# Extra table multiplications on TensorE in four of its waits, in an 8-core attention and gated-MLP kernel

## The chip, the cores and the metric

One Trainium2 chip, all 8 of its cores. Each core takes one of the 8 sequences of the batch and runs the same program on it; the cores exchange nothing. The time is the device time of the slowest core in microseconds (us), as the median of several runs. The 8 cores sit on two dies, cores 0 to 3 and cores 4 to 7.

## The reference

For each sequence `x` (256 tokens x 1024 features) and its context `ctx` of the same shape:

```
x = x + tanh(g_xattn) * autocorrelation(layernorm(x), ctx, ctx)
x = x + tanh(g_ffn)   * ffn(layernorm(x))
```

- `autocorrelation` splits the 1024 features into 8 heads. Per feature it correlates the normalised `x` with `ctx` over the 256 positions through a Fourier transform, takes the 11 largest lags of each feature with a softmax over them, and adds up copies of `ctx` that are shifted by these lags (clamped at the last position) and weighted.
- `ffn` is an RMS norm, a rounding of each token to 8-bit levels (scale: largest absolute value over 127), the gate and up products with weights of 2752 x 1024 that are rounded row by row in the same way, `silu(gate) * up`, a second rounding per token, and the down product with the rounded 1024 x 2752 weights.

All weights come in as f32, so each core loads them, finds each row's largest value, rounds, and transposes them itself.

## The kernel before, in words

Each engine runs a program written out by hand in `program`; the order of the work on an engine is the order of its calls, and engines meet at semaphores. A unit is a piece of weights: units 0 to 21 are 128 rows each of gate and up (`NI` = 22, the last one half), units 22 to 29 are 128 rows each of down. For each unit SP (the DMA queue) loads it, VectorE (DVE) finds the row maxima (L844, L850), GpSimd (POOL) rounds it (L546, L547, L551, L555; ScalarE takes the rest of a down unit, L673), TensorE (PE) transposes it block by block into one of 4 PSUM slots (L1175, L1182), and ScalarE (ACT) copies the slot to SBUF as bf16 (L647). On every engine the function `weights(end)` does this work up to unit `end`; the calls of it are laid between the other steps. A load waits until the unit that lay in its place has been transposed.

The other products of PE go to four PSUM banks in turn, in the order of the list `WORK`. `use(name)` waits until the previous content of the bank has been read (`bank_free`), and `filled` signals that the new content is there (`bank_full`).

The steps of PE in order, with h the half of the features:
- `spectra(0)` (L1189): Fourier transforms of keys and queries of half 0 with the table `const[:, C_FWD:C_FWDS]`, f32; `weights(1)`; `correlations(0)` (L1215); `spectra(1)`, `weights(3)`, `held(1)` (L1189).
- DVE meanwhile takes the largest lags of half 0 from the correlation: `largest(0)` (L893 to L906) with the semaphores `top16_done` and `taken16_done`, `keep(0)` (L913) with `mask_done`. ACT then scales the four heads (L723, `weights_done`). PE waits for that in `weight_transposes(0)` (L1224), and then does `weight_spectra(0)` (L1231), correlations of half 1, the aggregates (L1240, L1243, L1247, L1248), and the transposes of units up to 10 (`Q_AFTER` = 11).
- Between attention and MLP stands a chain over tokens: DVE's `residual` (L937), norms, `amx` (L996) and scales (L1005 to L1015), with POOL's powers (L618, L623) in it, and then ACT's rounding of the tokens (L775). Its semaphores are `var2_done`, `rstd2_done`, `mean_sq_eps_done`, `token_max_done`, `round_scale_done`, `tokens_rounded`. PE waits for the last of them at L1280, transposes the tokens, broadcasts the token scales (`s`, L1284, a 128x256 f32 product), and then alternates `gate_up(i)` (L1298) with `weights`.
- After the last `gate_up`, the hidden values are rounded per token: DVE's maxima (L1069, L1078), PE's transposes of them (`mx`, L1318), DVE's scales (L1083 to L1091, `hidden_inverse_done` at L1089 and `hidden_diag_done` at L1091), PE's broadcast (`rb`, L1322, 128x256 f32), DVE's rounding in six parts (L1101, L1106, `hidden_rounded`). The down products (L1330) follow part by part, with the last `weights` between them, and DVE scales and adds the result (L1110, L1117).

Of the kernel before, what the change touches and what calls it, by code (L numbers as in the profile page):

```python
# [17 lines left out]
P = 128  # L18
B, L, D, I = 8, 2 * P, 1024, 2752
HALF = D // 2  # L20
HEADS = HALF // P
# [37 lines left out]
C_FWD = 0  # L59
C_FWDS = 2 * P  # L60
# [47 lines left out]
def rows(i):  # L108

    return P if i < NI - 1 else LAST  # L110


def tiles_of(u):

    if u < NI - 1:
        return [(0, NK), (NK, 2 * NK)]
    if u == NI - 1:
        return [(0, NK)]
    return [(a, min(a + NK, NI)) for a in range(0, NI, NK)]
# [36 lines left out]
def work_use(*name):  # L156

    at = WORK.index(name)
    return at % WORK_BANKS, sum(WORK[n] is not None for n in range(at % WORK_BANKS, at, WORK_BANKS))
# [14 lines left out]
def split(u):  # L174

    return WD_SPLIT if u < UNITS - 1 else LAST_SPLIT


def rounded_before(u):

    return 2 * u if u < NI else 2 * NI - 1 + u - NI


def program(nc, io, out):
    ctx = ExitStack()
    with ctx:
        def sb(name, shape, dt=F32):
            return ctx.enter_context(nc.sbuf_tensor(name, shape, dt))

        def sem(name):  # L190
            return ctx.enter_context(nc.semaphore(name))


        const = sb("const", [P, C_END])
# [23 lines left out]
        veps, rstd, nmr, veps2, rstd2, rr2, ms, ms2, r2, a, amx, smax, s, rs, sc = col[:15]  # L218
# [118 lines left out]
        top16_done = sem("top16_done")  # L337
        pad_done = sem("pad_done")
        taken16_done = sem("taken16_done")
        exp_done = sem("exp_done")  # L340
        mask_done = sem("mask_done")
# [8 lines left out]
        var2_done = sem("var2_done")  # L350
        rstd2_done = sem("rstd2_done")
        centred_done = sem("centred_done")
        token_max_done = sem("token_max_done")
        rstd2_sq_done = sem("rstd2_sq_done")
        mean_sq_done = sem("mean_sq_done")
        mean_sq_eps_done = sem("mean_sq_eps_done")
# [5 lines left out]
        round_scale_done = sem("round_scale_done")  # L362
# [12 lines left out]
        hidden_inverse_done = sem("hidden_inverse_done")  # L375
# [11 lines left out]
        def table(first, j):  # L387
            return const[:, first + j * P:first + (j + 1) * P]
# [5 lines left out]
        def low(ap):  # L394

            return ap.bitcast(F16).rearrange("p (n two) -> p n two", two=2)[:, :, 0]

        def raw_gu(u):

            at, n = SLOT_OF[u] % 4 * 2 * D, 2 if u < NI - 1 else 1  # L400
            room = raw if SLOT_OF[u] < 4 else more_raw
            return room[:, at:at + n * D].rearrange("p (g d) -> p g d", g=n)
# [3 lines left out]
        def raw_wd(j):  # L406
            room = WD_ROOM[j]
            if room == 0:
                return q2_room[:, 0:I]
            if room == 1:  # L410
                return U_room[:, 0:I]
            if room > 4:
                at = (room - 5) * I
                return wT_room[:, at:at + I]
            at = (room - 2) * I
            return raw[:, at:at + I]
# [729 lines left out]
        def _(pe):  # L1146
            done = [0]

            def use(*name):
                b, n = work_use(*name)  # L1150
                if n:
                    pe.wait_ge(bank_free[b], n)
                return work[:, b, :]

            def filled(mm, *name):
                mm.then_inc(bank_full[work_use(*name)[0]], 1)

            def slot(u, n):
                at = transposed_before(u, n)
                if at >= T_SLOTS:  # L1160

                    pe.wait_ge(slot_free, at - T_SLOTS + 1)
                return slots[:, at % T_SLOTS]

            def weights(end):

                for u in range(done[0], end):
                    for n, (b0, b1) in enumerate(tiles_of(u)):
                        dst = slot(u, n)
                        for blk in range(b0, b1):  # L1170
                            if u < NI:
                                if blk == b0:
                                    pe.wait_ge(rounded_by_pool, rounded_before(u) + n + 1)
                                src = raw_gu(u)[:, n, (blk - b0) * P:(blk - b0 + 1) * P]
                                mm = pe.transpose(dst[:, blk - b0, :], low(src), ident16[:, :])  # L1175
                            else:
                                if blk == 0:
                                    pe.wait_ge(rounded_by_pool, rounded_before(u) + 1)
                                if blk == split(u) // P:
                                    pe.wait_ge(rest_rounded, u - NI + 1)  # L1180
                                r = rows(blk)
                                mm = pe.transpose(dst[0:r, blk - b0, :], low(raw_wd(u - NI)[:, blk * P:blk * P + r]),  # L1182
                                                  ident16[:, :])
                        mm.then_inc(slot_full, 1)
                done[0] = max(end, done[0])

            def spectrum(name, first, src, h):
                for i in range(2):
                    filled(pe.matmul(use(name, h, i), table(first, i), src[:, i, :], start=True, stop=True), name, h, i)  # L1189

            def spectra(h):

                pe.wait_ge(fold_done[h], 2)
                spectrum("k", C_FWD, kf, h)
                if h == 0:
                    pe.wait_ge(swapped_table_done, 2)
                    spectrum("ks", C_FWDS, kf, h)
                else:
                    held(0)
                pe.wait_ge(fold_done[h], 4)  # L1200
                spectrum("q", C_FWD, qf, h)

            def held(h):

                pe.wait_ge(held_table_in, 16)
                last = ck[:, 1, h * HALF:(h + 1) * HALF].unsqueeze(1).broadcast_to([P, 2, HALF])
                spectrum("u", C_FWDU, last, h)
# [11 lines left out]
            def weight_transposes(h):  # L1219
                pe.wait_ge(weights_done, HEADS * (h + 1))  # L1220
                for half in range(2):
                    bank = use("wt", h, half)
                    for n in range(HEADS):
                        mm = pe.transpose(bank[:, n * P:(n + 1) * P], W[:, n, half * P:(half + 1) * P], ident)  # L1224
                    filled(mm, "wt", h, half)

            def weight_spectra(h):
                for i in range(4):
                    if i % 2 == 0:
                        wait_emptied(pe, "wt", h, i // 2)  # L1230
                    filled(pe.matmul(use("wf", h, i), table(C_FWD, i % 2), WT[:, i // 2, :], start=True, stop=True),  # L1231
                           "wf", h, i)

            def aggregate(h, t):

                bank = use("agg", h, t)
                if t == 0:
                    pe.wait_ge(weighted_done, 2 * (h + 1))
                    for j in range(4):
                        pe.matmul(bank, agg_table(j), S1[h][:, j // 2, j % 2, :], start=(j == 0), stop=False)  # L1240
                    pe.wait_ge(key_prod_done, 2 * (h + 1))
                    for j in range(4):
                        mm = pe.matmul(bank, agg_table(j), KS[h][:, j // 2, j % 2, :], start=False, stop=(j == 3))  # L1243
                else:
                    pe.wait_ge(held_prod_done, 2 * (h + 1))
                    for j in range(4):
                        pe.matmul(bank, agg_table(j), US[h][:, j // 2, j % 2, :], start=(j == 0), stop=False)  # L1247
                    mm = pe.matmul(bank, const[:, C_SUM:C_SUM + P], S1[h][:, 1, 0, :], start=False, stop=True)  # L1248
                filled(mm, "agg", h, t)

            pe.wait_ge(fwd_in, 16)
            spectra(0)
            pe.wait_ge(const_in, 32)
            pe.wait_ge(ident_done, 1)
            weights(1)
# [1 line left out]
            spectra(1)  # L1257
            weights(3)
            held(1)
            weight_transposes(0)  # L1260
            weight_spectra(0)
            weights(4)
# [9 lines left out]
            aggregate(1, 0)  # L1272
            aggregate(1, 1)
            weights(Q_AFTER)
            pe.wait_ge(set_up, 2)
            for t in range(NT):
                dst = slot("q", t)
# [37 lines left out]
            bank = use("mx")  # L1315
# [2 lines left out]
                mm = pe.transpose(bank[:, t * P:(t + 1) * P], mx[:, t * P:(t + 1) * P], ident)  # L1318
            filled(mm, "mx")
            weights(NI + 2 * ABREAST)  # L1320
            pe.wait_ge(hidden_diag_done, 2)
            filled(pe.matmul(use("rb")[:, 0:L], ones[:, :], dg2[:, :, :], start=True, stop=True), "rb")  # L1322

# [13 lines left out]
                pe.wait_ge(slot_free, transposed_before(u, len(tiles_of(u)) - 1) + 1)  # L1337

            weights(NI + 2 * ABREAST)

            for n, (t, i0, i1) in enumerate(ROUNDED):
                if n in WEIGHTS_AT:
# [49 lines left out]
```

## Time and profile before

| | |
|---|---|
| median of 3 runs | 213.56 us (212.77 to 214.2) |
| the profiled execution | 211.18 us, span of the slowest core 209.4 us |
| span of the cores | 193.8 to 209.4 us |
| PE busy | 179.7 us (86% of the span) |
| DVE, ACT, POOL busy | 157.7, 117.5, 125.5 us |
| chain that ended last, by engine | PE 66%, DVE 12%, ACT 8%, DMA 7%, POOL 2% |
| DMA | 39.74 MB, mean 190 GB/s |

The page shows core 7, the slowest. Times in rows are in us from the start of the span. A row of a timeline merges neighbouring instructions of one line and ends with the idle time before it and what released the engine. One f32 product on PE appears as two MATMUL instructions. PEclk is the TensorE clock that was granted, as a share of its full 2.4 GHz; 0.50 is the lower level of 1.2 GHz.

### The profile page before, as it was taken

The page shows a single profiled execution, that of the slowest core. Times are in us where ns is not written, and L with a number is a line of the kernel's source. Part 1 is how long each engine was busy: PE and PEld are TensorE (multiplying, and loading weights), DVE is VectorE, ACT ScalarE, POOL GpSimd, SP SyncE. Part 2 cuts the span into 40 slices and gives each one's busy share as a digit, 9 for nine tenths or more (in the row PEclk, how much of TensorE's full clock was granted, in tenths as well). Part 3 has the DMA queues.
Part 4 walks back from the last instruction along what each step waited for, and adds up shares of the span by engine and source line. Part 5 has one row for each costly group of instructions (what it writes and reads, how often), then busy time and mean ns, then how long its engine had stood idle before and what let it go on. Part 6 is the DMA issues. An engine that isn't in the chain of part 4 may idle for free.

```text
span 209.4 us, 3357 instructions; the slowest of 8 cores (193.8 to 209.4 us)
## 1 busy us (share of the span) xinstructions
PE 179.7 (86%) x1250; PEld 128.5 (61%) x1250; DVE 157.7 (75%) x229; ACT 117.5 (56%) x181; POOL 125.5 (60%) x159
## 2 busy tenths in 40 slices
PE   0654998299999989990798999999999987999993
PEld 0212945249645454460687888888888765777672
DVE  0679599996798765998976686799789758998032
ACT  2243548572263491046955989677885795362730
POOL 1015998299980489978699999975858300018300
PEclk9999698568888888888578888888888886789999
DMA  5996985933572629999999955970680070000302
GB/s 140 303 305 176 355 270 151 294 102 92 171 223 76 244 49 322 311 280 337 358 304 331 334 229 191 351 268 0 198 340 4 2 274 0 0 3 0 103 31 70
DMA packets 8098, 39.74 MB, mean 190 GB/s; under 512 B 1299, under 2 KB 2580, under 8 KB 4370
## 3 DMA queue, kind: packets, MB, share of 16 engines
q1 hardware_dynamic: 7922, 39.00, 57.0%
q10 hardware_dynamic: 160, 0.52, 1.0%
q8 instruction: 10, 0.16, 0.3%
q14 instruction: 6, 0.05, 0.1%
HBM read 36.90 MB, written 1.05 MB: 181 GB/s over the span
## 4 chain that ended last, share of the span: by engine, by line
PE 66%; DVE 12%; ACT 8%; DMA 7%; POOL 2%; issue 2%; SPq 1%; DVEq 0%; ACTq 0%; POOLq 0%
PE work L1298 21%; PE work L1330 11%; PE slots L1175 8%; PE work L1231 5%; PE work L1215 5%; DMA raw<-in_wgu 4%; PE slots L1182 4%; DMA xl<-in_x 3%; ACT region L647 3%; PE work L1189 3%; DVE am L844 2%; PE work L1247 2%; PE work L1240 2%; PE work L1243 2%; DVE region L913 2%
## 5 line engine op out<-in xcount | busy, mean ns | idle before, releaser
L844 DVE TENSOR_REDUCE am<-raw 128x2 f32<-128x2048 f32 (+1 forms) x19 | 45.4, 2390 | 5.6 <-DMA raw<-in_wgu 5.1
L647 ACT ACTIVATE wT<-slots 128x1024 bf16<-128x1024 f16 x43 | 40.8, 1028 | 13.3 <-PE slots L1175 13.3
L1298 PE MATMUL work<-region,wT 128*128 128x256 bf16 (+1 forms) x352 | 48.2, 305 | 0.0
L1298 PEld LDWEIGHTS work<-region,wT 128*128 128x128 bf16 (+1 forms) x352 | 37.9, 109 | 7.5 <-issue 0.3
L551 POOL TENSOR_SCALAR raw<-raw,rw 128x1024 f32<-128x1024 f32 x32 | 36.5, 1152 | 1.5
L546 POOL TENSOR_SCALAR rw<-ram 128x2 f32<-128x2 f32 (+1 forms) x30 | 6.7, 223 | 42.6 <-DVE ram L850 41.0
L647 ACT ACTIVATE region<-slots 128x1024 bf16<-128x1024 f16 (+1 forms) x26 | 22.7, 958 | 9.3 <-PE slots L1182 9.3
L1330 PE MATMUL work<-region 128*128 128x256 bf16 (+1 forms) x176 | 23.6, 292 | 1.3 <-DVE region L1106 1.3
L1189 PE MATMUL work<-region,const 128*128 128x512 f32 x28 | 15.4, 696 | 9.5 <-DVE region L861 9.5
L1175 PEld LDWEIGHTS slots<-ident,raw 128*128 128x128 f16 x256 | 18.2, 110 | 7.9 <-issue 6.9
L1330 PEld LDWEIGHTS work<-region 128*128 128x128 bf16 (+1 forms) x176 | 17.5, 103 | 7.7 <-issue 2.4
L1175 PE MATMUL slots<-ident,raw 128*128 128x128 f16 x256 | 19.7, 242 | 2.8 <-POOL raw L551 2.8
L844 DVE TENSOR_REDUCE am<-region 128x2 f32<-128x2048 f32 (+2 forms) x9 | 21.6, 2396 | 0.0
L685 ACT ACTIVATE region<-work 128x512 f32<-128x512 f32 x20 | 11.5, 596 | 14.6 <-PE work L1189 6.6
L796 ACT ACTIVATE region<-region,ws 128x256 f32<-128x256 f32 (+1 forms) x22 | 11.0, 501 | 15.2 <-DVE region L1029 14.9
L631 POOL TENSOR_TENSOR region<-region 128x256 f32<-128x256 f32 x20 | 14.6, 740 | 4.7 <-ACT region L800 4.6
L1189 PEld LDWEIGHTS work<-region,const 128*128 128x128 f32 x28 | 5.8, 224 | 16.6 <-issue 12.5
L1029 DVE TENSOR_TENSOR region<-work,region 128x512 f32<-128x512 f32 x10 | 6.9, 690 | 11.2 <-PE work L1298 11.2
L551 POOL TENSOR_SCALAR region<-region,rw 128x1024 f32<-128x1024 f32 x11 | 12.2, 1119 | 0.6
L588 POOL TENSOR_TENSOR region<-region 128x1024 f32<-128x1024 f32 x4 | 9.4, 2362 | 3.5 <-ACT region L685 3.5
L1110 DVE SCALAR_TENSOR_TENSOR region<-work,cols,const 128x256 f32<-128x256 f32 x8 | 3.6, 478 | 10.0 <-PE work L1330 9.8
L1231 PE MATMUL work<-region,const 128*128 128x512 f32 x16 | 10.0, 785 | 0.2 <-ACT region L685 0.2
(125 smaller groups left out, 293.7 us busy)
## 6 DMA issues: line engine op xcount, KB each, us to landing
raw<-in_wgu SPq DMA_DIRECT2D x16, 1024.0 KB, 9.2
region<-in_wgu SPq DMA_DIRECT2D x5, 1024.0 KB, 14.0
region<-in_wd SPq DMA_DIRECT2D x3, 1376.0 KB, 11.1
raw<-in_wd SPq DMA_DIRECT2D x3, 1376.0 KB, 8.4
wT<-in_wd SPq DMA_DIRECT2D x2, 1376.0 KB, 9.9
region<-in_ctx SPq DMA_DIRECT2D x2, 512.0 KB, 9.2
xl<-in_x SPq DMA_DIRECT2D x4, 256.0 KB, 6.9
out<-xl SPq DMA_DIRECT2D x3, 256.0 KB, 2.2
```

Of the source, the lines that this page charges most:

```text
L551: pool.tensor_scalar(raw_gu(u)[:, g, :], raw_gu(u)[:, g, :], rw[:, u, g:g + 1], LOW_MAGIC, ALU.mult, ALU.add).then_inc(rounded_by_pool, 1)
L631: pool.tensor_tensor(hidden_unit(i), hidden_unit(i), gs[p % 2][:, i % 2, :], ALU.mult).then_inc(hidden_done, 1)
L647: act.activation(out_ap, src, ACT.Copy, bias=-HALF_MAGIC).then_inc(slot_free, 1)
L685: act.activation(out_ap, full(act, *name), ACT.Copy).then_inc(freed(*name), 1)
L796: act.activation(t, t, ACT.Silu, scale=ws[0:n, i, 0:1]).then_inc(silu_done, 1)
L844: dve.tensor_reduce(am[:, u, 0:n], src, AX_X, ALU.max, apply_absolute_value=True).then_inc(row_max_done, 1)
L1175: mm = pe.transpose(dst[:, blk - b0, :], low(src), ident16[:, :])
L1189: filled(pe.matmul(use(name, h, i), table(first, i), src[:, i, :], start=True, stop=True), name, h, i)
L1215: mm = pe.matmul(bank[:, n, :], PT[:, kind, eo, n * P:(n + 1) * P], table(C_INV, 2 * kind + eo), start=(kind == 0), stop=(kind == 1))
L1231: filled(pe.matmul(use("wf", h, i), table(C_FWD, i % 2), WT[:, i // 2, :], start=True, stop=True), "wf", h, i)
L1298: mm = pe.matmul(bank[0:n, g * L:(g + 1) * L], w, qT[:, k, :], start=(k == 0), stop=(k == NK - 1))
L1330: mm = pe.matmul(work[:, b, t * 2 * P:(t + 1) * 2 * P], q2_pairs[0:n, i // 2, t * P:(t + 1) * P, i % 2], wdT[0:n, at:at + 2, i, :], start= ...
```

## The change

A new function of the TensorE program multiplies a table of the kernel by itself into a PSUM bank, a 128x256 f32 product. Nothing reads the result: the next real product to that bank starts it anew. Four places call it, 26 products in all: 4 after `spectra(0)`; 9 after `held(1)`, behind waits for events of DVE's selection; 10 after the transposes of unit 10, two behind each of five events of the token chain; 1 before the `rb` product behind `hidden_inverse_done`, and 2 after it.

```diff
@@ the program of TensorE
+            def keep_busy(bank, times):
+
+                for _ in range(times):
+                    pe.matmul(bank[:, 0:2 * P], table(C_FWD, 0), const[:, C_FWD:C_FWDS], start=True, stop=True)
+
@@
             pe.wait_ge(fwd_in, 16)
             spectra(0)
+            keep_busy(use("corr", 0, 1), 4)
             pe.wait_ge(const_in, 32)
@@
             held(1)
+            bank = use("wt", 0, 0)
+            pe.wait_ge(top16_done, HEADS)
+            keep_busy(bank, 1)
+            for event in (taken16_done, mask_done):
+                for n in range(HEADS):
+                    pe.wait_ge(event, n + 1)
+                    keep_busy(bank, 1)
             weight_transposes(0)
@@
             weights(Q_AFTER)
+            bank = use("s")
+            for event, n in ((var2_done, 2), (rstd2_done, 1), (mean_sq_eps_done, 1), (token_max_done, 2), (round_scale_done, 1)):
+                pe.wait_ge(event, n)
+                keep_busy(bank, 2)
             pe.wait_ge(set_up, 2)
@@
             weights(NI + 2 * ABREAST)
+            pe.wait_ge(hidden_inverse_done, 1)
+            keep_busy(use("rb"), 1)
             pe.wait_ge(hidden_diag_done, 2)
@@
             weights(NI + 2 * ABREAST)
+            keep_busy(use("down", 0), 2)
 
```

## Rows read from the trace of the kernel before

**Rows 1.** TensorE clock of core 7 in 40 slices of its span, in tenths.

```profile
PEclk9999698568888888888578888888888886789999
```

**Rows 2.** Span of a core and the mean of its granted TensorE clock.

```profile
core 1: 209.2 us, clock 0.825
core 2: 196.3 us, clock 0.948
```

**Rows 3.** Windows of core 7: length, busy PE, PEld, DVE, ACT, POOL, PEclk, DMA, GB/s.

```profile
17.20:19.50 2.30, 0.00 (x0) 0.01 (x1) 2.25 (x4) 0.61 (x2) 1.72 (x4) 1.00 0.68 146
21.20:24.60 3.40, 3.40 (x18) 3.40 (x18) 1.38 (x2) 2.07 (x4) 3.40 (x4) 0.50 1.04 383
35.90:38.20 2.30, 0.00 (x0) 0.00 (x0) 2.30 (x7) 0.00 (x0) 1.26 (x1) 0.81 0.67 182
40.50:45.10 4.60, 4.60 (x12) 2.82 (x13) 4.53 (x5) 4.10 (x7) 3.50 (x7) 0.50 0.63 192
94.70:99.70 5.00, 0.00 (x0) 0.00 (x0) 4.19 (x12) 3.39 (x5) 4.33 (x7) 0.81 0.97 326
100.50:106.50 6.00, 5.97 (x49) 5.37 (x49) 5.90 (x7) 5.65 (x9) 4.34 (x8) 0.50 0.98 340
174.80:178.20 3.40, 3.40 (x28) 2.95 (x26) 3.33 (x5) 1.14 (x3) 0.00 (x0) 0.50 0.00 0
191.00:206.00 15.00, 14.81 (x139) 11.32 (x136) 5.07 (x10) 6.07 (x8) 4.45 (x4) 1.00 0.18 62
```

**Rows 4.** Chain that ended last, core 7, pieces in order: start, us, what.

```profile
42.46 5.38 PE work L1231 x8
63.80 4.27 PE work L1247 x8
70.39 4.49 PE work L1231 x8
77.01 8.32 DMA raw<-in_wgu
106.81 4.21 PE work L1298 x32
```

**Rows 5.** Timeline of PE, core 7.

```profile
40.49 1.97 PE L1224 MATMUL work<-const,region 128*128 128x128 f32 x8 [4.59 <-ACT region L723]
172.42 0.81 PE L1322 MATMUL work<-region,ones 128*128 128x256 f32 x2
174.55 1.77 PE L1330 MATMUL work<-region 128*128 128x256 bf16 x8 [1.32 <-DVE region L1106]
```

**Rows 6.** Timeline of DVE, core 7.

```profile
24.98 2.29 DVE L844 TENSOR_REDUCE am<-raw 128x2 f32<-128x2048 f32 x1 [2.37 <-DMA raw<-in_wgu]
27.39 0.69 DVE L883 TENSOR_TENSOR region<-work,region 128x512 f32<-128x512 f32 x1
170.98 0.17 DVE L1089 RECIPROCAL cols<-cols 128x2 f32<-128x2 f32 x1
```

**Rows 7.** Core 5: a window (columns as in Rows 3) and a row of PE's timeline.

```profile
21.20:24.60 3.40, 3.40 (x33) 3.40 (x33) 2.12 (x3) 2.52 (x4) 3.32 (x3) 1.00 1.05 412
...
40.06 1.97 PE L1224 MATMUL work<-const,region 128*128 128x128 f32 x8 [5.43 <-ACT region L723]
```

**Rows 8.** Chain that ended last, core 5, at two places.

```profile
72.19 9.13 DMA raw<-in_wgu
...
97.31 1.01 PE slots L1280 x8
```

**Rows 9.** Timeline of POOL, core 7.

```profile
102.34 2.22 POOL L551 TENSOR_SCALAR region<-region,rw 128x1024 f32<-128x1024 f32 x2
```

**Rows 10.** Waits of DVE between 100 and 170 us, core 7: total, times, longest.

```profile
DVE region L1029 <- PE work L1298: 11.2, 8, 2.7
```

**Rows 11.** Windows of core 0, columns as in Rows 3.

```profile
101.50:104.60 3.10, 3.10 (x32) 3.10 (x31) 3.03 (x5) 2.75 (x5) 2.84 (x5) 0.50 0.83 291
104.70:108.00 3.30, 3.30 (x28) 2.74 (x27) 1.99 (x2) 0.88 (x1) 3.04 (x5) 0.81 0.80 279
```

## The prediction

> **What bounds the kernel now.** I read the row of granted clocks over the span first [rows 1]. In core 7 it stands at 9 or 8 tenths, except for four dips to between 5 and 7. The spans of the cores come second: core 1, with 209.2 us nearly as slow as core 7, has a mean clock of 0.825, core 2 has 0.948 and is 13 us shorter [rows 2]. So the clock of PE sets the time, above all in the second half, where the chain of waits runs through PE. Third come windows around the dips [rows 3]. Each dip has the same form. PE idles (17.2 to 19.5, 35.9 to 40.5, 94.7 to 100.5, 173.2 to 174.5 us), the clock falls to 0.50, its lower level of 1.2 GHz, late in the wait or just after it, and PE then works at that level with full busy time: 3.4 us, 4.6 us, 6.0 us and 3.4 us. I call these places 1 to 4; the change puts its products exactly there. Outside them the clock is 1.00 or 0.81.
>
> **What the products cost.** At 0.81, four f32 products of 512 columns take 4.27 us in a stream [L1247, rows 4], so one of 256 columns takes 4.27/8 = 0.53 us. Standing alone, one of the new shape takes up to 0.81 us with its end [L1322, rows 5]. In a burst I take 0.53; at 0.50 it is 0.53 x 0.81/0.50 = 0.87 us, at 1.00 0.43 us. No place adds a DMA or touches the queues of SP and POOL; what stands behind the new waits on PE waited already for something later, except in place 4.
>
> **What the clock gives back.** Work at 0.50 that would run at 0.81 saves 1 - 0.50/0.8125 = 0.385 of its time; against 1.00 it saves half.
>
> *Place 1.* Four products at 1.00 take 1.7 us and lie in an idle time of 2.3 us [rows 3]. The bank is that of the swapped keys, which ACT emptied at the same time as the others, before the wait. Their cover is POOL's rounding of unit 0; were it gone, they would cost 1.7 us. If the clock holds, PE saves 0.5 x 3.4 = 1.7 us in `correlations(0)`. But DVE, whose selection follows, does not wait for PE there: it is held by a load until 24.98, does the maxima of unit 2, and takes the correlation at 27.39 without an idle time [rows 6]. Core 5 had no dip at this place, and its PE goes on behind place 2 at 40.06, only 0.4 us sooner than core 7's [rows 7, 5]. Bounds: 0 to 0.9 us (POOL's products of half 1 could start that much sooner, since they wait for PE's queries). I take 0.
>
> *Place 2.* The nine products need 9 x 0.53 = 4.7 us at 0.81, against a wait of 4.59 us [rows 5]. The last stands behind the last `mask_done`, and after that DVE's reciprocal and four scalings on ACT (L723) follow before PE can go on. So an overrun is between 0 and 0.2 us, and if place 1 makes PE arrive earlier, it is nothing. Behind the wait, 4.6 us run at 0.50 [rows 3]; 0.385 of that is 1.77 us. A lower bound is given by the same eight instructions of L1231 in the other half, 5.38 us against 4.49 us at 0.81 [rows 4]: 0.9 us. ACT's copies between transposes and spectra don't get faster, so I take 1.4 us. Not all of it arrives. Further on, the chain goes through a load that starts when PE has transposed, 77.01 in core 7 and 72.19 in core 5 [rows 4, 8]. Core 5 is 4.8 us ahead there, and 3.2 us ahead at L1280 (97.31 against 100.5 [rows 8, 3]), as its load takes 9.13 us against 8.32. Two thirds of 1.4 leave 1.0 us. Bounds 0.6 and 1.8.
>
> *Place 3.* Ten products, two per event, take 5.3 us at 0.81 in a wait of 5.8 us. They start at 94.7 behind an event that has come; the last pair waits for the round scale, 99.2, and ends at 100.3, before PE goes on at 100.5. Overrun 0 to 0.2 us; I take 0. The 6.0 us behind it [rows 3] would save 0.385 x 6.0 = 2.3 us. But the transposes of unit 12, the last in front of `gate_up(0)`, need POOL's rounding, which ends at 102.34 + 2.22 = 104.56 [rows 9]. One tile of eight transposes follows, 0.6 us, so `gate_up(0)` cannot start before 105.2, and it starts at 106.81 [rows 4]. I take 1.6 us. From there on DVE waits for PE, 11.2 us in 8 waits [rows 10], so PE sets the pace and the gain is carried to the tail.
>
> *Place 4.* The product before `rb` lies on the path. `hidden_inverse_done` is there at 171.15 [L1089, rows 6], while PE reaches this point only at 172.42 behind transposes that wait for ACT; `rb`, DVE's rounding and the down products all shift by 0.53 us (0.81 as upper bound). The two products after `rb` take 1.06 us in a wait of 1.32 us [rows 5] and cost nothing. If the clock holds, 3.4 us at 0.50 save 1.3 us. Net +0.8 us gained, between -0.8 and +1.3.
>
> **The sum.** Core 7 gains 0 + 1.0 + 1.6 + 0.8 = 3.4 us, and 209.4 becomes 206.0. Core 1 is at 209.2 [rows 2] and was at the lower level for a shorter time behind place 2; I estimate 0.8 + 1.1 + 0.8 = 2.7 for it, so 206.5 sets the span: 2.9 us less. The profiled execution took 211.18 us (1.8 us around the span) and would take 208.3. It lies 2.4 us under the median of the runs; the gain being the same there, 213.56 becomes 210.7. I say **210.6 us**. The forecast's own range is 208.0 to 212.3: all upper bounds together give 5.6 us less, all lower ones (0, 0.6, 1.1, -0.5) 1.2 us less. A measurement of this kernel can tell about 1% from no change, 2.1 us.
>
> **A rule against part of it.** In core 0 the clock rose at 104.6 after 3.1 us at 0.50 in which PE did nothing but the 32 transposes of L1175 [rows 11]: transposes do lift the clock in this trace. The Trainium skill (TensorE: Matmul & The Clock Gate, Part 4) says that transposes don't count as PE activity in the way that products do. By that rule places 1 and 4, where transposes fill most of the time around the products, would still dip: place 4 would then only cost its 0.5 us, and the sum would be 0 + 1.0 + 1.6 - 0.5 = 2.1 us, so 211.5 us. The row of core 0 speaks against the rule.
>
> **Rivals.**
> - *The gain is eaten by the shared limit of the clock.* Core 7 ran at 0.81 for most of its span [rows 1], the mean of core 2 is far above that [rows 2], and core 7 returned to 1.00 for its last 15.0 us [rows 3]. If denser PE work keeps all cores at 0.81 to the end, these 14.8 busy us take 1/0.8125, 3.4 us more, and if it begins before 30 us, up to 0.5 us more. The gain of 2.9 becomes a loss of 0.5 to 1.0: 214.3 us. The Trainium skill (TensorE: Matmul & The Clock Gate, Part 1) describes a peak-current limiter that takes a die to 13/16 of the clock once three of its cores run dense products; the 0.81 of the trace agrees with the number. For: the products add 13 us of PE work per core. Against: 26 products in 209 us are little beside 180 busy us, and the runs at 213.56 may well hold this state already. Chance 0.13.
> - *Slower: the products don't hold the clock, and run late at the lower level.* If the clock falls as now, then in place 2 four products are through by 38.2, and five at 0.87 end at 42.5 instead of 40.5: 2.0 us. Place 3 overruns by 0.3 us, place 4 pays 0.5 for the first and 0.4 for the overrun of the pair. That is 3.2 us with no gain: 216.8 us. It decides at one point: whether such products count as work for the clock. Against it: after place 2 the clock rose at 45.1 behind f32 products of the same kind (L1231). Chance 0.06.
> - *By the rule on transposes*, worked out above: 211.5 us. Chance 0.11.
> - *The gain is hidden anyway.* Loads or POOL's rounding set the pace between 75 and 130 us more than I think, and only place 4 is left: 213 us. Against: PE is the releaser in DVE's waits [rows 10]. Chance 0.08.
> - The forecast: 0.62.
>
> **How the numbers follow.** The time is that of the forecast, 210.6. The range takes its own and reaches over the rule on transposes, the hidden gain and the milder half of the limiter: 208.0 to 214.2. Faster by over 1% (under 211.4): 0.85 of the forecast and half of the transposes' case, 0.53 + 0.05 = 0.58, and a little of the others: 0.60. Slower by over 1% (over 215.7): the late products and the worst of the limiter, 0.08. The rest, 0.32, is within 1%.
>
> **What would show it.** In the changed kernel's clock row, the dips at places 2 and 3 must be gone in the slow cores; L1231 of half 0 must take 4.5 us instead of 5.38, and L1280 to the start of L1298 4.7 us instead of 6.3. In place 1 a dip may go with no effect on when DVE starts L883. In place 4, L1322 must start 0.5 us later after L1089 than before, with the first L1330 at 1.1 us instead of 1.77. It is wrong if a slow core's clock falls in the presence of the products, if L1224 waits for a late product and no longer for ACT, if core 7 no longer returns to 1.00 at the end, or if the start of L1280 doesn't move although L1231 gets faster.

## The result and the profile after

The changed kernel takes 209.81 us (median of 6 runs, 208.45 to 210.79), the kernel before 213.05 us beside it. The ratio is 0.984, with a 95% interval of 0.981 to 0.987: 3.2 us less, clear of the 1% that a measurement can tell. Here and in e5 to e8, a ratio with its interval comes from those executions alone in which the two dies had like spans and clocks, and so can differ a little from that of the medians. The profiled execution took 209.40 us, with a span of 207.6 us on its slowest core, now core 6.

The row of granted clocks over the span of core 6, in tenths, and the first lines of the page:

```profile
span 207.6 us, 3464 instructions; the slowest of 8 cores (203.0 to 207.6 us)
PE 189.5 (91%) x1302; PEld 135.1 (65%) x1302; DVE 158.9 (77%) x229; ACT 117.3 (56%) x181; POOL 126.2 (61%) x159
PEclk9996998888888888888888888888888888889999
```

Of the four dips of [rows 1] none is left in core 6. The one 6 stands in the fourth slice, before place 1: it belongs to a wait that the change doesn't touch (e11 below). PE has 52 more MATMULs, two for each of the 26 products. The windows of core 6 (length, busy PE, PEld, DVE, ACT, POOL, PEclk, DMA share, GB/s) that answer to those of core 7 in [rows 3]:

```profile
36.80:41.50 4.70, 4.70 (x19) 3.77 (x17) 4.67 (x10) 1.72 (x5) 1.41 (x1) 0.81 0.77 246
41.50:45.10 3.60, 3.43 (x13) 2.01 (x13) 3.53 (x5) 3.60 (x6) 2.66 (x4) 0.81 0.63 262
95.00:101.00 6.00, 5.64 (x20) 4.01 (x20) 5.19 (x12) 3.46 (x5) 5.16 (x7) 0.81 1.00 332
101.00:106.00 5.00, 4.36 (x53) 3.78 (x53) 4.93 (x5) 5.00 (x8) 3.27 (x7) 0.81 0.93 308
174.20:178.20 4.00, 3.97 (x40) 3.40 (x41) 3.90 (x6) 2.19 (x3) 0.00 (x0) 0.81 0.02 4
188.50:204.00 15.50, 15.31 (x143) 11.87 (x141) 6.88 (x12) 6.83 (x11) 5.81 (x6) 1.00 0.17 58
```

The waits of places 2 and 3 are filled (4.70 of 4.70 us, 5.64 of 6.00 us), and the work behind them runs at 0.81 and no longer at 0.50. The timeline of PE in core 6, in the changed kernel's lines (`keep_busy` is L1190, the spectra of the weights L1236, the token transposes L1297, `gate_up` L1315, `rb` L1341, the down products L1349):

```profile
36.78 4.90 PE L1190 MATMUL work<-const 128*128 128x256 f32 x18
41.54 1.27 PE L1229 MATMUL work<-const,region 128*128 128x128 f32 x8
42.98 4.49 PE L1236 MATMUL work<-region,const 128*128 128x512 f32 x8 [0.17 <-ACT region L685]
...
96.56 4.57 PE L1190 MATMUL work<-const 128*128 128x256 f32 x16 [0.36 <-POOL cols L618]
101.06 0.69 PE L1297 MATMUL slots<-ident,region 128*128 128x128 f16 x8
...
105.27 0.69 PE L1175 MATMUL slots<-ident,region 128*128 128x128 f16 x8 [0.29 <-POOL region L551]
105.78 4.38 PE L1315 MATMUL work<-region,wT 128*128 128x256 bf16 x32
...
171.57 0.82 PE L1190 MATMUL work<-const 128*128 128x256 f32 x2
172.21 0.70 PE L1341 MATMUL work<-region,ones 128*128 128x256 f32 x2
172.73 1.23 PE L1190 MATMUL work<-const 128*128 128x256 f32 x4
174.23 1.23 PE L1349 MATMUL work<-region 128*128 128x256 bf16 x8 [0.27 <-DVE region L1106]
```

The eight instructions of the spectra take 4.49 us against 5.38 [rows 4]. The nine products of place 2 take 4.9 us and end just as L1229 can start (in cores 1 and 7 L1229 starts 0.1 us later than ACT would let it); those of place 3 end in time for L1297. In front of `gate_up(0)` PE now waits 0.29 us for POOL's rounding, which is what is late next. The first down products take 1.23 us against 1.77 [rows 5]; the product in front of `rb` stands alone on the path.

Not every core looks like this. The row of PE's timeline and the window are those of core 5: there PE waited 1.51 us for the first event of place 3, and the clock was at 0.50 from 90.6 to 94.0 us, over the products themselves:

```profile
90.78 6.74 PE L1190 MATMUL work<-const 128*128 128x256 f32 x20 [1.51 <-DVE cols L990]
```

```profile
90.60:93.90 3.30, 3.12 (x7) 2.36 (x8) 2.63 (x6) 0.77 (x1) 2.69 (x4) 0.50 0.97 335
```

The ten products take 6.74 us there and L1297 starts 0.4 us late, but `gate_up(0)` still waits for POOL, so nothing is lost.

The spans of the cores tell a second thing. Cores 2 and 3, at 196.3 and 193.8 us in the kernel before, are slower now:

```profile
core 1: 207.5 us, clock 0.840
core 2: 204.2 us, clock 0.863
core 3: 206.6 us, clock 0.861
core 6: 207.6 us, clock 0.848
```

**Where the clock fell.** The traces of all 8 cores in the 14 profiled executions of this study (112 core traces) can be counted. The table says in how many cores the granted clock fell to 0.50 at a place (starting between 36 and 48 us, between 84 and 107 us, and from 155 us to shortly behind `rb`), with and without the products there; place 3 leaves out e12, which doubles them.

| place | without its products | with them |
|---|---|---|
| 2 | 40 of 40 | 0 of 72 |
| 3 | 32 of 32 | 22 of 72 |
| 4 | 26 of 40 | 4 of 72 |

Of the 22 falls at place 3, 17 are in cores that were never at 0.81, 5 in cores that were at 0.81 by then, and none in the 18 cores that were at 0.81 early (such a core was the slowest in 8 of the 14 executions). In those 5 PE had waited 1.5 us for the first event of the place, in the other cores at 0.81 no more than 0.6 us; one core of e12 waited 1.5 us and did not fall. All 4 falls at place 4 are in cores that were never at 0.81. At place 1, 46 of 72 cores without its products fell between 18.4 and 25 us and none of the 40 with them; 10 of these 40 had fallen at 15 to 17 us, before the products.

**Where the time went, stage by stage.** Some stages repeat closely: `gate_up(0)` to `rb` took 65.77 to 65.82 us in all 40 cores at 0.81 without the product in front of `rb`. So stages tell more than medians of whole runs. The table takes the same 112 core traces and sorts them by the core's clock: *early*, at 0.81 from 20 to 32 us on; *late*, at 0.81 from 56 to 80 us on; *none*, never at 0.81. "With" and "without" say whether the kernel had the products of that place, in whatever form; the stages that reach L1280 or `gate_up(0)` leave out e12. Means in us, the number of cores in brackets.

| stage | cores | without | with |
|---|---|---|---|
| place 2: first transpose of weights (L1224) to the end of the second correlations | early | 12.67 (10) | 11.28 (18) |
| | late | 11.30 (14) | 9.67 (26) |
| | none | 11.62 (16) | 9.67 (28) |
| from the same start to the token transposes (L1280) | early | 60.05 (10) | 58.70 (18) |
| | late | 55.42 (8) | 55.19 (26) |
| | none | 55.43 (14) | 55.08 (28) |
| place 3: L1280 to `gate_up(0)` | early | 5.75 (10) | 4.72 (18) |
| | late | 5.64 (8) | 4.59 (26) |
| | none | 5.37 (14) | 4.47 (28) |
| the product in front of `rb`: `gate_up(0)` to `rb` | early, late | 65.78 (40) | 66.42 (28) |
| `rb` to the first down product | early, late | 2.13 (40) | 2.02 (28) |
| the pair behind `rb`: first down product to the end | early | 33.79 (12) | 33.13 (16) |
| | late | 36.93 (12) | 35.97 (28) |

For an early core, as cores 1 and 7 of the kernel before are, this sums to 1.35 + 1.03 - 0.64 + 0.11 + 0.66 = 2.5 us, for a late one to 0.23 + 1.05 - 0.64 + 0.11 + 0.96 = 1.7 us. In whole runs it was 3.2 us (first measurement) and 2.3 us (e5). Not every mean is sharp. Drawing the early cores anew gives 95% intervals of 0.7 to 2.0 us for the 1.35, of 0.75 to 1.3 us for the 1.03 and of 0.1 to 1.2 us for the 0.66, so the sum and the whole runs agree within what they can tell. The sum starts at L1224 and holds nothing of what comes before.

### The profile page after: what moved, and what is told of

Same layout as the page of the kernel before. It is cut to its first block, busy times and chain, and to the rows that moved or that the text cites. A ratio compares the mean times of both kernels' runs of the same rounds, so it can differ in the third digit from the quotient of the medians.

```text
span 207.6 us, 3464 instructions; the slowest of 8 cores (203.0 to 207.6 us)
## 1 busy us (share of the span) xinstructions
PE 189.5 (91%) x1302; PEld 135.1 (65%) x1302; DVE 158.9 (77%) x229; ACT 117.3 (56%) x181; POOL 126.2 (61%) x159
## 3 DMA queue, kind: packets, MB, share of 16 engines
HBM read 36.90 MB, written 1.05 MB: 183 GB/s over the span
## 4 chain that ended last, share of the span: by engine, by line
PE 58%; DVE 18%; DMA 8%; ACT 7%; issue 3%; POOL 2%; SPq 1%; DVEq 0%; ACTq 0%; POOLq 0%
PE work L1315 21%; PE work L1349 11%; PE slots L1175 6%; DVE am L844 4%; PE work L1236 4%; DMA xl<-in_x 4%; DMA raw<-in_wgu 4%; PE slots L1182 3%; ACT region L647 3%; PE work L1220 2%; PE work L1252 2%; PE work L1245 2%; PE work L1248 2%; PE work L1194 2%; DVE region L913 2%
## 5 line engine op out<-in xcount | busy, mean ns | idle before, releaser
L647 ACT ACTIVATE wT<-slots 128x1024 bf16<-128x1024 f16 x43 | 40.8, 1028 | 14.5 <-PE slots L1175 14.5
L1315 PE MATMUL work<-region,wT 128*128 128x256 bf16 (+1 forms) x352 | 48.2, 306 | 0.0
L1315 PEld LDWEIGHTS work<-region,wT 128*128 128x128 bf16 (+1 forms) x352 | 38.0, 110 | 7.4 <-issue 0.3
L551 POOL TENSOR_SCALAR raw<-raw,rw 128x1024 f32<-128x1024 f32 x32 | 37.3, 1176 | 1.5
L1194 PE MATMUL work<-region,const 128*128 128x512 f32 x28 | 18.4, 814 | 10.4 <-DVE region L861 10.4
L1349 PE MATMUL work<-region 128*128 128x256 bf16 (+1 forms) x176 | 22.9, 287 | 0.3 <-DVE region L1106 0.3
L1349 PEld LDWEIGHTS work<-region 128*128 128x128 bf16 (+1 forms) x176 | 17.3, 102 | 6.3 <-issue 2.3
L1175 PEld LDWEIGHTS slots<-ident,raw 128*128 128x128 f16 x256 | 17.7, 108 | 4.3 <-issue 3.4
L1194 PEld LDWEIGHTS work<-region,const 128*128 128x128 f32 x28 | 6.6, 255 | 18.9 <-DMA const<-in_const 8.1
L1175 PE MATMUL slots<-ident,raw 128*128 128x128 f16 x256 | 18.8, 238 | 0.0
L1190 PE MATMUL work<-const 128*128 128x256 f32 x52 | 14.7, 435 | 0.9 <-DVE cols L990 0.6
L1190 PEld LDWEIGHTS work<-const 128*128 128x128 f32 x52 | 11.0, 219 | 5.0 <-issue 2.3
```

Of the source, the lines that this page charges most:

```text
L551: pool.tensor_scalar(raw_gu(u)[:, g, :], raw_gu(u)[:, g, :], rw[:, u, g:g + 1], LOW_MAGIC, ALU.mult, ALU.add).then_inc(rounded_by_pool, 1)
L647: act.activation(out_ap, src, ACT.Copy, bias=-HALF_MAGIC).then_inc(slot_free, 1)
L1190: pe.matmul(bank[:, 0:2 * P], table(C_FWD, 0), const[:, C_FWD:C_FWDS], start=True, stop=True)
L1315: mm = pe.matmul(bank[0:n, g * L:(g + 1) * L], w, qT[:, k, :], start=(k == 0), stop=(k == NK - 1))
L1349: mm = pe.matmul(work[:, b, t * 2 * P:(t + 1) * 2 * P], q2_pairs[0:n, i // 2, t * P:(t + 1) * P, i % 2], wdT[0:n, at:at + 2, i, :], start= ...
```

## Experiments

Theory: the products hold the granted clock, and the gain is what the work behind each wait then saves, less what lies on the path. Rivals: the gain is hidden by the loads; the products only delay; the shared limit of the clock takes it back. The ratios of e1 to e4 and e9 to e12 are those of medians; with the 6 to 11 executions on each side their 95% intervals, from drawing the executions anew, are about 0.5 to 1% to either side, and those of e1 to e4 all hold 1.000. So single runs decide little below 1%, and the stages decide.

**e1: place 1 alone.** 4 of the 26 products.

```diff
             spectra(0)
+            keep_busy(use("corr", 0, 1), 4)
```

> Only the four products after spectra(0) (place 1). Theory (the clock is the whole effect, and it pays only where the next engine waits for PE): the dip at 19 to 24 us goes in some cores, DVE's start of L883 stays within 0.3 us of the kernel before, the time stays within 0.5 us of before (ratio 0.998 to 1.002). Rival (every us at the lower level is worth its saving): PE saves 1.7 us, ratio 0.992.

Measured: 211.68 us against 211.39, ratio 1.001. PE and DVE of core 4, which is an early core:

```profile
17.15 1.89 PE L1190 MATMUL work<-const 128*128 128x256 f32 x8
21.20 4.51 PE L1220 MATMUL work<-const,region 128*128 128x128 f32 x32
24.36 2.29 DVE L844 TENSOR_REDUCE am<-raw 128x2 f32<-128x2048 f32 x1 [1.60 <-DMA raw<-in_wgu]
26.77 0.69 DVE L883 TENSOR_TENSOR region<-work,region 128x512 f32<-128x512 f32 x1
```

No core of this execution fell to 0.50 between 19 and 24 us. The correlations take 4.51 us here, where core 7 needed 5.42 us before, and DVE still waits for a load (1.60 us) and starts L883 behind its maxima. The products hold the clock and gain nothing that shows: the time of L1224, the end of the next wait, is 40.5 to 40.8 us on average without place 1 and 40.5 to 41.1 with it. Early cores start L1224 0.4 us later with place 1 (-0.2 to 0.9), so a small cost isn't excluded.

**e2: place 2 alone.** The 9 products behind `held(1)`.

> Only the nine products behind held(1) (place 2). Theory: the dip behind 38 us goes in all cores, weight_spectra(0) takes 4.5 us instead of 5.4, a third of 1.4 us is lost in the load at 77 us, 1.0 us less in all: ratio 0.995 (0.992 to 0.998). Rival (the gain is hidden by the loads): ratio 1.000 with L1280 starting when it did before. Rival (late products): ratio 1.005 or more.

Measured: 211.04 us against 211.39, ratio 0.998; by means 1.000 (0.995 to 1.005), so the whole runs show no gain. The clock held at place 2 in all 8 cores, and over all kernels with the place the stage to the end of the correlations is 1.4 us shorter in early cores. But core 0 of this run (never at 0.81) and core 3 of the kernel before (the same) show where that goes:

```profile
40.26 1.09 PE L1229 MATMUL work<-const,region 128*128 128x128 f32 x8 [1.00 <-ACT region L723]
41.70 3.70 PE L1236 MATMUL work<-region,const 128*128 128x512 f32 x8 [0.35 <-ACT region L685]
...
59.05 0.61 PE L1175 MATMUL slots<-ident,raw 128*128 128x128 f16 x8 [0.49 <-POOL raw L551]
...
94.59 2.05 PE L1292 MATMUL slots<-ident,region 128*128 128x128 f16 x16 [6.03 <-ACT region L775]
```

```profile
40.50 1.97 PE L1224 MATMUL work<-const,region 128*128 128x128 f32 x8 [5.24 <-ACT region L723]
42.30 4.86 PE L1231 MATMUL work<-region,const 128*128 128x512 f32 x8
...
94.38 2.05 PE L1280 MATMUL slots<-ident,region 128*128 128x128 f16 x16 [5.43 <-ACT region L775]
```

Both reach the token transposes at nearly the same time, although the spectra take 3.70 us in one and 4.86 in the other: at 1.00, PE waits for rounded weights later on. Over all cores that were still at 1.00 there, 0.3 us of the 1.7 to 1.9 us arrive at L1280 (-0.3 to 1.0). In early cores 1.35 of 1.39 us arrive on average (60.05 to 58.70), with an interval of 0.7 to 2.0 us. So the rival "hidden by the loads" holds in cores at 1.00, and for the most part not in early ones.

**e3: place 3 alone.** The 10 products of the token chain.

> Only the ten products in the chain over tokens (place 3). Theory: L1280 starts when it did, from there to the first gate_up 4.7 us instead of 6.3, the largest part of the gain: 1.2 to 1.6 us less, ratio 0.993 (0.991 to 0.996). Rival (POOL's rounding hides it): ratio 0.998 or more.

Measured: 210.34 us against 211.39, ratio 0.995. Core 7:

```profile
97.87 4.57 PE L1190 MATMUL work<-const 128*128 128x256 f32 x16 [0.35 <-POOL cols L618]
102.38 0.69 PE L1289 MATMUL slots<-ident,region 128*128 128x128 f16 x8
...
106.59 0.68 PE L1175 MATMUL slots<-ident,region 128*128 128x128 f16 x8 [0.29 <-POOL region L551]
107.10 4.37 PE L1307 MATMUL work<-region,wT 128*128 128x256 bf16 x32
```

From L1289 to `gate_up(0)` 4.72 us, as expected, and POOL is the releaser in front of it. Without the products the same stage took 5.0 to 6.2 us in early cores, more the longer the clock stayed at 0.50 behind L1280. So the place gives 1.0 us on average, and against the 6.14 us of core 7 in the kernel before 1.4 us. In core 5 of this run the clock fell to 0.50 at 94.4 us, with the products under way since 92.1; L1289 came 1.1 us late, and by the 4.72 us of the other cores `gate_up(0)` was late by 0.15 us.

**e4: place 4 alone**, the product before `rb` and the two after it.

> Only the product before rb and the two after it (place 4). Theory: 0.5 us paid before rb, 1.3 us given back where the clock fell before, net 0.8 us less, ratio 0.996 (0.993 to 1.000). Rival (the first product lies in a wait anyway, nothing is paid): ratio 0.994. Rival (clock falls anyway): ratio 1.002.

Measured: 210.32 us against 211.39, ratio 0.995. All its cores at 0.81 have 66.43 us to `rb`, 2.02 behind it and 35.9 to 36.0 to the end. Against the 65.78 and 2.13 us without them, 0.54 us is paid (0.65 - 0.11), and up to 1.0 us comes back.

**e5: the changed kernel again**, beside which e6 to e8 are read.

> The changed kernel as it is, with all four places, beside which the others of this call are read. Theory: ratio to the kernel before 0.984 as first measured (0.980 to 0.988). On the shared limit of the clock, theory A (the products bring more cores to 0.81): all 8 cores are at 0.81 from some point on in nearly every execution, where the kernel before leaves two to six cores at 1.00. Theory B (which cores are limited has nothing to do with the change): the count of cores at 0.81 is that of the kernel before.

Measured: 209.13 us against 211.41, 0.989 by the medians; ratio 0.9865 (0.978 to 0.995). Three of the six executions had all 8 cores at 0.81 and three only 2 to 4, so theory A holds in half of them.

**e6: all places without the product before `rb`.**

```diff
-            pe.wait_ge(hidden_inverse_done, 1)
-            keep_busy(use("rb"), 1)
```

> All places, but without the one product before rb (place 4); the two after it stay. Theory (it lies on the path and costs 0.5 us, and the other two hold the clock without it): 0.5 us less than all four places. Rival (it is needed, the clock of some slow core falls at 172 to 178 us without it): 1.3 - 0.5 = 0.8 us more than all four places. Second rival (hidden): no difference.

Measured: 208.39 us against 211.41, ratio 0.985 (0.976 to 0.993), 0.7 us below e5, a difference that whole runs don't settle. Core 1:

```profile
167.42 0.81 PE L1339 MATMUL work<-region,ones 128*128 128x256 f32 x2
168.06 1.22 PE L1190 MATMUL work<-const 128*128 128x256 f32 x4
169.56 1.23 PE L1347 MATMUL work<-region 128*128 128x256 bf16 x8 [0.27 <-DVE region L1106]
```

`gate_up(0)` to `rb` is back at 65.78 us in all six cores at 0.81, and the first down products still take 1.23 us: the pair alone held the clock. The product before `rb` costs 0.54 us and gives cores at 0.81 nothing that these runs show. All 4 falls at place 4 with the pair in place came without it (4 of 16 cores at 1.00, against 0 of 12 with it), but such cores don't set the time.

**e7: products of a constant tile.** Each product as two 128x128 products of ones by ones, and a wait for the tile of ones (`set_up`) in front of each group.

```diff
+                pe.wait_ge(set_up, 2)
                 for _ in range(times):
-                    pe.matmul(bank[:, 0:2 * P], table(C_FWD, 0), const[:, C_FWD:C_FWDS], start=True, stop=True)
+                    for half in range(2):
+                        pe.matmul(bank[:, half * P:(half + 1) * P], ones[:, :], ones[:, :], start=True, stop=True)
```

> The same 26 products in shape and place, each as two 128x128 products of the constant tile of ones by itself. Theory A (the products' power brings cores to 0.81): with operands that never change, fewer cores at 0.81 than with the tables, a shorter span of the median core; the clock holds at places 2 to 4 as before, ratio 0.980. Theory B (the limit comes from the kernel's own work, run sooner and denser): the same count of cores at 0.81, and the time of the changed kernel, ratio 0.984. Rival (constant operands don't count as work for the clock): the dips are back, ratio 1.00.

Measured: 209.03 us against 211.41, the time of e5; ratio 0.986 (0.968 to 1.003). In the four cores at 0.81 the clock held at places 2 to 4 as with the tables, so the products need no varied data for that. (Two cores at 1.00 fell at place 3, as with the tables.) Cores at 0.81 in an execution: 5.0 on average, 5.7 in e5, 4.5 in the kernel before; between these, with 6 and 8 executions, nothing is settled.

**e8: transposes in place of products**, place 1 left out.

```diff
-                    pe.matmul(bank[:, 0:2 * P], table(C_FWD, 0), const[:, C_FWD:C_FWDS], start=True, stop=True)
+                    for part in range(4):
+                        pe.transpose(bank[:, part * P:(part + 1) * P], table(C_FWD, 0), ident)
```

> Places 2 to 4 with four 128x128 f32 transposes of a table in the place of each product, place 1 left out. Theory (transposes count for the clock): no dips at places 2 to 4, ratio 0.984 to 0.988. Rival (they do not): the clock falls at 38 and 99 us as before, the late transposes at the lower level delay the first work behind places 2 and 3, ratio 1.00 to 1.02.

Measured: 208.29 us against 211.41, ratio 0.981 (0.971 to 0.991). Core 0, windows (columns as above) and PE:

```profile
36.00:40.50 4.50, 3.40 (x30) 2.93 (x27) 4.47 (x10) 1.69 (x5) 1.24 (x1) 1.00 0.92 299
90.00:95.70 5.70, 5.28 (x39) 4.64 (x37) 4.89 (x12) 2.92 (x4) 4.84 (x7) 0.81 0.99 333
168.00:171.00 3.00, 2.73 (x30) 2.28 (x29) 2.90 (x6) 1.14 (x3) 0.00 (x0) 0.81 0.02 5
```

```profile
35.09 4.46 PE L1191 MATMUL work<-const 128*128 128x128 f32 x36
...
91.23 4.50 PE L1191 MATMUL work<-const 128*128 128x128 f32 x32 [0.42 <-POOL cols L618]
```

In the four cores at 0.81 transposes hold the clock as products do, and every stage has the value of the products within 0.1 us (9.66, 4.72, 66.36, 35.95 us). Two cores at 1.00 fell at place 3, which happens with products too.

**e9, e10, e11: what the single places suggest.** e9 has places 2 and 3 and only the pair of place 4; e10 is e9 with transposes; e11 is e9 with four products more in the wait before the first query spectra:

```diff
+                if h == 0:
+                    keep_busy(use("q", 0, 0), 4)
                 pe.wait_ge(fold_done[h], 4)
                 spectrum("q", C_FWD, qf, h)
```

> Places 2 and 3 as in the change, and of place 4 only the two products after rb; no place 1. From what the single places showed (place 1 0, place 4's first product a cost), this should be the best of the four: theory 0.5 us below the changed kernel, ratio 0.981 (0.977 to 0.985). Rival (place 1 helps in combination, by bringing PE to place 2 sooner): ratio 0.984 to 0.988.

> As e9, with four 128x128 f32 transposes in the place of each product. Theory (both kinds hold the clock, at the same time of PE): the same time as e9, ratio 0.981. Rival (transposes draw less and leave more cores at 1.00): fewer cores at 0.81 than in e9.

> As e9, with four more products in the wait before the first query spectra (13 to 15 us), where some cores fall to the lower level at 14 to 16 us and need 3.7 us instead of 1.7 for these spectra. Theory (DVE's selection of half 0 is held by a load that lands at 25 us, but in these cores by PE): the latest of these cores starts L883 up to 1.5 us sooner, ratio 0.3% below e9. Rival (the load holds all): the time of e9.

Measured: 208.05, 207.57 and 208.77 us against 209.36 for the kernel before, ratios 0.994, 0.991, 0.997. The ratios expected, 0.981 and a little less, were missed. The kernel before was 2 us faster here than beside e1 to e8 (one of its 11 executions took 200.1 us, with no core at 0.81), and the changed kernel itself wasn't run beside them. The medians are as low as in e6 and e8, up to 2.2 us below the changed kernel's own in its two measurements. The stages are those of the table, with 65.78 and 2.13 us around `rb`: by them e9 and e10 lie 0.53 us below the changed kernel, and by whole runs the four variants e6, e8, e9 and e10 cannot be told apart. e10 had 4.3 cores at 0.81 on average against 6.0 in e9 (8 and 6 executions), e8 5.3 against 5.7 in e5: its rival stays open. e11 kept the clock at 1.00 from 13 to 19.8 us in all 8 cores; four of them fell at 19.8 to 22 us, the other four not at all there. In its core 3

```profile
13.12 1.89 PE L1190 MATMUL work<-const 128*128 128x256 f32 x8
15.33 1.98 PE L1194 MATMUL work<-region,const 128*128 128x512 f32 x4 [0.32 <-DVE region L861]
26.23 2.29 DVE L844 TENSOR_REDUCE am<-raw 128x2 f32<-128x2048 f32 x1 [3.46 <-DMA raw<-in_wgu]
28.64 0.69 DVE L883 TENSOR_TENSOR region<-work,region 128x512 f32<-128x512 f32 x1
```

the spectra take 1.98 us, and DVE then waits 3.46 us for the load of unit 2 all the same. The rival held there: the load sets this part.

**e12: place 3 alone, doubled**, 4 products per event.

> Place 3 alone with four products per event instead of two, 20 in all. At 0.81 they take 10.6 us in a wait of 5.8 us and end 4.9 us too late. Theory (a late product costs its full time, less what POOL's rounding hid before): L1280 starts 4.8 us later, the first gate_up 2.2 us later than in the kernel before, ratio 1.010. Rival (PE has slack there): ratio 0.995 as with place 3 alone.

Measured: 211.65 us against 209.36, ratio 1.011, but with an interval from 0.96 to 1.02, since three of its executions had no core at 0.81 and took 201 to 202 us. The stage is clearer. Core 2:

```profile
90.07 10.76 PE L1190 MATMUL work<-const 128*128 128x256 f32 x40 [0.41 <-DVE cols L990]
100.66 1.22 PE L1289 MATMUL slots<-ident,region 128*128 128x128 f16 x16
```

PE goes from the last late product straight to L1289. From L1224 the late cores (6 of them) need 59.4 us to L1289 and 63.2 us to `gate_up(0)`, against 55.2 and 60.8 in kernels without places 2 and 3 (6 cores): 4.2 and 2.4 us later, where 4.8 and 2.2 were expected. The 6 values lie between 62.6 and 64.4 us, the others between 59.4 and 63.5, so the size is rough. A product that overruns its wait costs its time, less what another engine hid before.

## Why the prediction was right, and where its steps were not

The forecast was 210.6 us, the median 209.81, and the mechanism was the right one: in the slowest cores the clock held and the work behind the waits ran at 0.81. That the number came out so close is partly luck. Core 7 was forecast to gain 3.4 us; the stages of an early core add up to 2.5 us, with place 2 above its forecast and places 3 and 4 below. Step by step:

- *Price of a product*: 0.53 us in a burst; 4.9 us for nine with their end, right.
- *Place 1*: forecast 0, and e1 shows no gain. The dip went and DVE, held by a load, gained nothing.
- *Place 2*: 1.4 us of the stage was right (12.67 to 11.28 in early cores). The step "two thirds of 1.4 leave 1.0" rested on the wrong core: core 5 ran at 1.00 there, and in cores at 1.00 only 0.2 to 0.35 us arrive on average. In early cores, which are at 0.81, it was 1.35 us on average; with 0.7 to 2.0 as its interval, the 1.0 isn't refuted as a number.
- *Place 3*: the end of the stage was right to 0.1 us (4.72 after L1280, bound by POOL's rounding [rows 9], which is now the releaser). The gain of 1.6 us was mis-sized: 1.4 us in core 7 (6.14 before) and 1.0 us over the early cores.
- *Place 4*: the cost of the product before `rb`, forecast 0.53 us, was 0.54. The first down products take 1.23 us where 1.1 was expected. What the clock gives back was forecast at 1.3 us and measured 0.96 in late and 0.66 in early cores, since not every core without the products fell there, and early cores regain 1.00 at the end at a time that doesn't move with them.
- *The rule on transposes*: the reading of core 0 [rows 11] was right, and e8 shows the same for whole waits. The Trainium skill (TensorE: Matmul & The Clock Gate, Part 4) says that the full clock doesn't engage for transposes; in core 0 of e8 it stayed at 1.00 and 0.81 through waits with nothing but transposes, and at places 2 and 3 every core without products or transposes fell to 0.50, so here the measurement decides against it.
- *The rival of the shared limit*: half of it came true. In the six executions of the first measurement all 8 cores of the changed kernel were at 0.81 for most of the span; cores 2 and 3 were 8 and 13 us slower in the profile than before. The slowest core had been at 0.81 anyway, so the time doesn't show it; whether more limited cores make the slowest of them a little slower was not measured. The other half, that denser work keeps core 7 at 0.81 to its end, was wrong: the last 15.5 us of core 6 still ran at 1.00.
- *Late products*: this sign of being wrong did show, and seldom in the core that sets the time (once, in e9). At place 2 the clock never fell, and the products made L1229 late by up to 0.4 us in 14 of the 18 early cores. At place 3 it fell over the products in 5 of the 26 late cores, core 5 of the changed kernel among them, and L1280 came up to 1.1 us late; POOL's rounding hid all but 0.15 us of that. The forecast of no overrun at place 3 holds for early cores alone.
- *The range*: its lower end counts -0.5 us for place 4, whose own bound was -0.8, and 1.1 us for place 3, which is worked out nowhere. With -0.8 the smallest gain would be 0.9 us and not 1.2.

## What to carry to other kernels

Where PE waits a few us for other engines and the next stretch of PE is on the path, fill the wait with throwaway products or transposes into a bank that is due next, each released by an event of the chain it waits for, and check in the clock row of every core that the dip is gone: at place 3, where PE first waits for the event that lets the first product go, 22 of 72 cores still fell. A product in front of that event was not tried. It pays by the work behind the wait, and only if that work is the bound: price it on a core at the clock of the slowest one, and don't put such a product where PE's own inputs are there already. With all cores at work, compare stages of single cores at the same clock; the medians of a few runs hide effects of 0.5%.

## What the hardware showed

- **Cores went to 0.81 in pairs**, (0,1), (2,3), (4,5), (6,7), each pair for itself: in the kernel before, cores 0 and 1 were at 0.81 from 30 us on and cores 2 and 3 of the same die never. The Trainium skill (TensorE: Matmul & The Clock Gate, Part 1) describes a limit of 13/16 for a whole die once three of its cores run dense products; the 0.81 agrees, the whole die doesn't.
- **The limited stretch was of nearly one length.** In the 28 early cores it began between 20 and 32 us and ended, with dips to 0.50 inside, 159 to 161 us later (once 156.5, where it ended in a dip), whatever the kernel. Behind the end PE was as busy as before (15.31 of 15.50 us in core 6 above) and ran at 1.00. Core 1 of the changed kernel:

```profile
28.00:29.00 1.00, 1.00 (x4) 0.38 (x2) 1.00 (x2) 0.74 (x2) 0.92 (x2) 1.00 0.85 360
31.00:33.00 2.00, 2.00 (x15) 1.05 (x13) 2.00 (x9) 1.58 (x5) 0.66 (x1) 0.81 0.88 225
188.00:189.00 1.00, 1.00 (x8) 0.76 (x8) 1.00 (x1) 0.92 (x4) 1.00 (x1) 0.81 0.00 0
191.00:193.00 2.00, 2.00 (x25) 1.59 (x24) 1.79 (x5) 0.46 (x2) 1.90 (x3) 1.00 0.03 8
```

- **It is worth more than the change.** Cores at 0.81 took 207 us in the kernel before and 205 us in the changed one (medians), cores without it 195 us in both. So in cores at 1.00 the products gain nothing that the spans show, though single stages are shorter there too; what takes it back was not traced.
- **More cores were limited with the products**: 6.5 of 8 on average in 31 executions of e5, e6, e9, e11 and the first measurement, 4.2 in the 33 of the kernel before, 3.6 in the 30 with a single place, 4.8 in 17 with transposes, 5.0 in 8 with constant operands (counted by spans over 200 us). The executions ran on different chips, but beside each other on one chip it was 6.3 in e5 and e6 against 4.5 in the kernel before (1.8 more, 0.2 to 3.3), and on another 5.8 in e9 and e11 against 4.4 (1.5 more, -0.1 to 3.1). That the products cause it is likely and not shown, and whether transposes spare it stays open.
